# Two early loads on ScalarE's queue, an identity made on the chip, and products of zeros in more of TensorE's waits

## The chip, the cores and the metric

One Trainium2 chip, all 8 NeuronCores; each core works alone on its own part of the sequence, and no core waits for another. The time is the device time of one execution in microseconds, that of the slowest core. Cores 0 to 3 are one die, cores 4 to 7 the other.

## The reference, cut to what matters

```python
xn = _layernorm(x, axis=-1)                       # x: (4, 512, 128)
x = x + attention(xn, Wqkv, Wout, head_scales, head_dirs)   # "main": causal, 8 heads of 16
      + ffn(xn, wqkv, ...)                                  # "win": two layers
# one layer of ffn:
h = shift_token(x)                 # second half of the features comes from the token before
q, k, v = split(h @ wqkv)          # 8 heads of 64, 512 columns each
q = l2norm(q) * qs; k = l2norm(k) * ksc
q, k = rotary_xpos(q, k)           # cos, sin and a scale of each position
o = local_attention(q, k, v)       # windows of 64, with the window before
x = x + o @ wo
h = shift_token(x); h = layernorm(h); a, g = split(h @ w1 + b1)
x = x + (a * gelu(g)) @ w2 + b2
```

## The kernel before, in words

Each core holds 512 token rows of one batch (4 tiles of 128 rows) and gives out 320 of them. The work is a list of named steps (`ORDER`, lines 205 to 232), written out by hand. Every engine walks the same list and issues only its own share of each step, so the list fixes the order on each engine; semaphores order the engines among themselves. `@b` after a step is its PSUM bank, `/D` or `/A` moves its elementwise part to VectorE or ScalarE.

**The start.** All 13 input tensors are loaded by SyncE's DMA queue, in the order of the `load` steps (function `load`, line 817): load 0 is `xi`, the first token tile together with a 128x128 f32 identity (128 KB); load 1 is `xtok`, the other three token tiles (192 KB); load 2 is the query third of the windowed layer's weights (`Wf`, 256 KB); load 5 is `first` (217 KB), which holds the q and k scales, the rope factors of the first tile, and small constants; loads 3, 9 and 4 are the key third, the main branch's weights `Wm`, and the value third; loads 6, 8, 11 and 12 follow.

VectorE takes mean and variance of tile 0 (`stats 0`, line 1081), then of the other three (`stats 1`), and only then normalizes tile 0 (`xn 0`, line 1092); GpSimd makes the reciprocal root between them (`rsx`, line 926). TensorE transposes the normalized tiles against the identity (`xT`, line 1322), VectorE and ScalarE copy the result to `xs` (L1107, L977). Then `qkv 0 0` (queries of tile 0, needs load 2), `xT 1`, `qkv 0 1` (needs load 3), `mqkv 0` (main queries, needs `xcopy 1`, ScalarE's copy at L629). VectorE goes in order: `xn 1`, `neg 0` (L1097, which needs `first`), `tables 0 0` (L645), the `xcopy 0` copies (L775), `rope 0 0` (L1178), the upper copy of `xT 1` (L1107), and only behind that can ScalarE's `xcopy 1` run, which releases `mqkv 0`. From `mqkv 0` on TensorE has a long run of projections (mostly `qkv`, 128x512 f32 products) before the attention steps.

**Zeros.** `zeros(n)` (line 1304) issues n bf16 products of a tile of zeros, 128x512 each, into the bank `acc`, which nothing reads before `mpv`. Nine are issued at the very start and two right after `xT 0`. `zeros` waits for nothing; on TensorE everything behind them in program order stands behind them.

**ScalarE and GpSimd at the start.** ScalarE begins with a load of its function table (L962) and has its first activation at `xT 0`. GpSimd begins with five small sets of memory (L910 to L918), four of which TensorE waits for, and then waits for `rsx 0`.

Of the kernel before, what the change touches and what calls it, by code (L numbers as in the profile page):

```python
# [20 lines left out]
U16 = mybir.dt.uint16  # L21
ALU = mybir.AluOpType
# [3 lines left out]
P = 128  # L26
# [230 lines left out]
         "mmax", "mmaxT", "mexp", "mden")  # L257
BANKS = 7

ZEROS = (9, 2)  # L260


CENTRE, DEN = range(2)
# [18 lines left out]
def constants(second):  # L282

    f32 = np.zeros((N_F32, P, P), np.float32)
    m = np.zeros((N_BF16, P, P), np.float32)
    k, n = np.arange(P)[:, None], np.arange(P)[None, :]
    m[IDENTB] = k == n
    f32[CENTRE] = (k == n) - 1.0 / D
    f32[DEN] = k == 32 * (n // 32) + MD
    m[CAUS] = np.where(n <= k, 0.0, NEG)  # L290
    m[CAUST] = np.where(n >= k, 0.0, NEG)
    i = k % WIN
    win = np.where(np.where(n < WIN, n >= i, n - WIN <= i), 0.0, NEG)
    m[WINB] = np.where(k < WIN, np.roll(win, WIN, axis=1), win)
    m[WINX] = np.roll(m[WINB], WIN, axis=0)
    m[WINF] = win if second else np.where(n < WIN, NEG, win)
    m[WINP] = np.where(n % WIN <= i, 0.0, NEG)
    f = np.float32
    half = np.arange(0, FD, 2).astype(f)
    t = (np.arange(T) if second else np.maximum(np.arange(T) - PAD, 0)).astype(f)  # L300
    freqs = t[:, None] * (f(1.0) / f(10000.0) ** (half / f(FD)))[None, :]
    base = (half + f(0.4 * FD)) / f(1.4 * FD)
    scale = base[None, :] ** ((t - T // 2) / f(WIN // 2))[:, None]
    cos, sin, scale = (a.astype(f) for a in (np.cos(freqs), np.sin(freqs), scale))
    rope = np.stack([cos * scale * f(QK_SCALE), sin * scale * f(QK_SCALE), cos / scale, sin / scale]).astype(f)


    stack_rows = np.ones((KM - KPAD + KMAX - KPAD, MH, T), np.float32)
    stack_rows[0:2] = 0
    if not second:  # L310
        stack_rows[0, :, :P] = stack_rows[0, :, 6 * WIN:7 * WIN] = NEG
    stack_rows[1, :, LAST:] = NEG
    stack_rows[KM - KPAD + 1] = 0
    stack_rows[KM - KPAD + 1, :, P:2 * P] = 1
    pair = rope[:, PAD:PAD + WIN].reshape(2, 2, WIN, HALF).transpose(0, 2, 1, 3).reshape(P, 2, HALF)
    rope = rope[:, C0:].reshape(2, 2, NTW, P, HALF).transpose(3, 2, 0, 1, 4)
    rope[:WIN, 0, 0] = rope[WIN:, 0, 0]
    return np.eye(P, dtype=np.float32), f32.transpose(1, 0, 2), bf16_bits(m).transpose(1, 0, 2), pair, rope, bf16_bits(stack_rows)


def build(nc, x_first, x_rest, x_rows, Wqkv, wqkv, in_first, in_after, rope, layers, tail, consts, masks, stack_rows, out):
# [31 lines left out]
    with ExitStack() as ctx:  # L353
# [8 lines left out]

        cf = sb("cf", [P, N_F32, P])
        cb = sb("cb", [P, N_BF16, P], BF16)
        xi = sb("xi", [P, 2, D])
        identf, identb = xi[:, 1, :], cb[:, IDENTB, :]
        zero = sb("zero", [P, 1, P], BF16)
        Wm = sb("Wm", [P, 3 * D])

# [97 lines left out]
        s_vpe = sem("x_var_eps")  # L467
        s_halo = sem("halo_cleared")
        s_zero = sem("zeros_set")
        s_rsx = sem("x_rstd")  # L470
        s_rows_in = sem("stack_rows_in")
        s_mm0 = sem("main_max_rest_cleared")
# [331 lines left out]
        def rows_plus_bias(eng):  # L804
# [3 lines left out]
            for j in range(NCK):  # L808
                at = xres[0:CHUNKS[j][2], slots(j), :]
                eng.tensor_tensor(at, at, b2row[0:CHUNKS[j][2], :].rearrange("p (a d) -> p a d", a=1)  # L810
                                  .to_broadcast([CHUNKS[j][2], CHUNKS[j][1], D]), ALU.add).then_inc(s_rows, 1)

        block = ctx.enter_context(nc.Block())

        @block.sync
        def _(sp):
            def load(sp, k):

                if k == 0:
                    sp.dma_start(xi[:, :, :], x_first).then_inc(s_x[0], 16)  # L820
                elif k == 1:
                    sp.dma_start(xtok[:, :, :], x_rest).then_inc(s_x[1], 16)
                elif k < 5:
                    w = k - 2
                    sp.dma_start(Wf[:, 0, INNER * w:INNER * (w + 1)], wqkv[0, :, INNER * w:INNER * (w + 1)])\
                        .then_inc(s_wf[w], 16)
                elif k == 5:
                    sp.dma_start(first[:, :], in_first).then_inc(s_first, 16)
                elif k == 6:
                    sp.dma_start(rp[:, :, :, :, :], rope).then_inc(s_rope_rest, 16)  # L830
                elif k == 8:
                    sp.dma_start(after[:, :], in_after).then_inc(s_after, 16)
                elif k == 9:
                    sp.dma_start(Wm[:, :], Wqkv).then_inc(s_main, 16)
                elif k == 11:
                    sp.dma_start(cb[:, :, :].bitcast(U16), masks).then_inc(s_masks, 16)
                elif k == 12:
                    sp.dma_start(stk[KPAD:KM, :, :].bitcast(U16), stack_rows[0:KM - KPAD]).then_inc(s_rows_in, 16)
                    sp.dma_start(stq[KPAD:KMAX, :, :].bitcast(U16), stack_rows[KM - KPAD:, :, 0:OWN]).then_inc(s_rows_in, 16)
                elif k < 15:  # L840
                    l = k - 13
                    sp.dma_start(lay[:, l, :], layers[l]).then_inc(s_lay[l], 16)
                elif k == 15:
                    sp.dma_start(cf[:, :, :], consts).then_inc(s_consts, 16)
                elif k == 16:
                    sp.dma_start(Wf[:, 1, :], wqkv[1]).then_inc(s_wf1, 16)
                elif k == 17:
                    sp.dma_start(tl[:, :, :], tail).then_inc(s_tail, 16)
                else:
                    assert k == 18  # L850
                    for j in range(NCK):
                        sp.dma_start(xres[0:CHUNKS[j][2], slots(j), :], rows_of(x_rows, j)).then_inc(s_xr, 16)

            def stacks(w, p, sem_, n):

                sp.wait_ge(sem_, n)
# [5 lines left out]
            for st in steps:  # L862
                kind = st[0]

                if kind == "mqkv" and st[1] < 2:
                    stacks(st[1], 0, *ready("part0", st[1]))
                elif kind == "split":
                    w = st[1]
                    stacks(w, 1, s_p1, w + 1)
                    stacks(w, 2, s_p2, w + 1)  # L870
                elif kind == "load":
                    load(sp, st[1])
                elif kind == "mmaxT":

                    sp.wait_ge(s_mmT, 1)
                    for i in range(2):
                        sp.dma_start(stq[KMAX:KM, :, P * i:P * i + P], mmT[N_MAX * i:N_MAX * (i + 1), :])\
                            .then_inc(s_mst, 16)
                    for a in range(2):
                        sp.dma_start(stq[KMAX:KM, a:MH:2, 2 * P:OWN],  # L880
                                     mmT[2 * N_MAX:3 * N_MAX:2, WIN * a:WIN * a + WIN]).then_inc(s_mst, 16)
                elif kind == "v":

                    n = st[1]
                    l, t = tile_of(n)
                    i = t - TILE0
                    sp.wait_ge(*ready("v", n))
                    if i:
                        if l:
                            sp.wait_ge(done["pv"], valued(n - NTW))  # L890
                        sp.dma_start(ve[0:WIN, i, :, :], va[0:WIN, i, :, :]).then_inc(s_ve[i], 16)
                    if i + 1 < NTW:
                        if l:
                            sp.wait_ge(done["pv"], valued(n - NTW + 1))
                        if not packed(n):
                            sp.dma_start(ve[WIN:P, i + 1, :, :], va[WIN:P, i, :, :]).then_inc(s_ve[i + 1], 16)
                        else:
                            for a in range(2):
                                sp.dma_start(ve[WIN:P, 1, FH // 2 * a:FH // 2 * (a + 1), :], vp[WIN * a:WIN * a + WIN, :, :])\
                                    .then_inc(s_ve[1], 16)  # L900
                elif kind == "out":
                    j = st[1]
                    sp.wait_ge(s_yo, j + 1)
                    sp.dma_start(rows_of(out, j), yo[0:CHUNKS[j][2], slots(j), :]).then_inc(s_out, 16)
# [2 lines left out]
        @block.gpsimd  # L907
        def _(pool):

            pool.memset(mhalf[:, :], -0.5).then_inc(s_pset, 1)  # L910
            pool.wait_ge(s_pset, 1)
            pool.memset(mean1[:, :], 1.0 / D).then_inc(s_pset, 1)
# [41 lines left out]
        def _(act):  # L954
# [4 lines left out]
            def table(name):  # L959

                if tables[-1:] != [name]:
                    act.preload_act_table_set(name)  # L962
                    tables.append(name)

            table(EXP_LOG)
            for st in steps:
                kind = st[0]
# [332 lines left out]
        def _(pe):  # L1300
# [6 lines left out]
                    mm(acc[:, :], zero[:, 0, :], zero[:, :, :].to_broadcast([P, 4, P]))  # L1307

            pe.wait_ge(s_zero, 1)
            zeros(ZEROS[0])  # L1310
            pe.wait_ge(s_x[0], 16)
            pe.wait_ge(s_pset, N_PSET)
            for st in steps:
                kind = st[0]
                if kind in FILLS:
                    wait_emptied(pe, st)
                if kind == "xT":
# [3 lines left out]
                        pe.wait_ge(s_xn, x_slots(g).start + k + 1)  # L1321
                        i = pe.transpose(o[:, P * k:P * k + P], xn[:, t, :], identf)
                    i.then_inc(done[kind], 1)
                    zeros(0 if g else ZEROS[1])
                elif kind == "mqkv":
                    pe.wait_ge(s_main, 16)
                    if st[1] == 1:
# [344 lines left out]
```

## Time and profile before

| | |
|---|---|
| Time, median of 3 runs | 96.56 us (95.44, 96.56, 97.01) |
| Profiled execution, its own time | 95.78 us |
| Span of its slowest core (core 5) | 94.0 us |
| Spans of the other cores | 91.1 to 92.7 us |
| TensorE busy, slowest core | 84.6 us (90%) |
| VectorE / ScalarE / GpSimd busy | 76.1 / 56.8 / 33.7 us |
| Chain that ended last, by engine | PE 58%, DVE 17%, DMA 7%, issue 5%, POOL 4%, ACT 4% |

The engines are called PE (TensorE), PEld (its weight loads), DVE (VectorE), ACT (ScalarE), POOL (GpSimd) and SP (SyncE); SPq is SP's DMA queue. The busy share is a mean over the whole span; the first 18 us look different from the rest, and they are where the change lies. The granted clock of TensorE is given as a share of its full 2.4 GHz. A small table of spans for each core comes first among the rows below, because the time is that of the slowest core alone.

### The profile page before, as it was taken

The page shows a single profiled execution, that of the slowest core. Times are in us where ns is not written, and L with a number is a line of the kernel's source. Part 1 is how long each engine was busy: PE and PEld are TensorE (multiplying, and loading weights), DVE is VectorE, ACT ScalarE, POOL GpSimd, SP SyncE. Part 2 cuts the span into 40 slices and gives each one's busy share as a digit, 9 for nine tenths or more (in the row PEclk, how much of TensorE's full clock was granted, in tenths as well). Part 3 has the DMA queues.
Part 4 walks back from the last instruction along what each step waited for, and adds up shares of the span by engine and source line. Part 5 has one row for each costly group of instructions (what it writes and reads, how often), then busy time and mean ns, then how long its engine had stood idle before and what let it go on. Part 6 is the DMA issues. An engine that isn't in the chain of part 4 may idle for free.

```text
span 94.0 us, 2492 instructions; the slowest of 8 cores (91.1 to 94.0 us)
## 1 busy us (share of the span) xinstructions
PE 84.6 (90%) x846; PEld 59.4 (63%) x846; DVE 76.1 (81%) x187; ACT 56.8 (60%) x176; POOL 33.7 (36%) x44
## 2 busy tenths in 40 slices
PE   5928999999767899998997999999999999999990
PEld 2214263463344588867985865667679768999980
DVE  0269997896999998995677799999999999944751
ACT  5004434858469859364540798999999892508520
POOL 4131003793966904833020047276543400032000
PEclk9998557999999999999999999999999999999999
DMA  1979704596461399200000002860003200000002
GB/s 52 131 178 292 263 8 102 141 133 60 113 145 31 69 290 396 112 0 7 0 0 0 0 6 56 183 274 5 7 3 75 71 7 0 0 7 0 0 0 70
DMA packets 5436, 7.73 MB, mean 82 GB/s; under 512 B 731, under 2 KB 4203, under 8 KB 5419
## 3 DMA queue, kind: packets, MB, share of 16 engines
q1 hardware_dynamic: 5424, 7.58, 31.9%
q8 instruction: 7, 0.11, 0.6%
q14 instruction: 5, 0.04, 0.2%
HBM read 5.07 MB, written 0.16 MB: 56 GB/s over the span
## 4 chain that ended last, share of the span: by engine, by line
PE 58%; DVE 17%; DMA 7%; issue 5%; POOL 4%; ACT 4%; SPq 1%; DVEq 0%; ACTq 0%; POOLq 0%
PE ps L1302 47%; DMA first<-in_first 7%; DVE turns L1178 5%; POOL turns L668 4%; PE ps L1422 4%; PE ps L1376 4%; DVE mmx L1271 4%; PE acc L1302 3%; DVE ss L1146 3%; ACT L962 1%; DVE turns L659 1%; ACT sq L1011 1%; ACT gl L1042 1%; DVE xa L1222 1%; ACT xT L629 1%
## 5 line engine op out<-in xcount | busy, mean ns | idle before, releaser
L1302 PE MATMUL ps<-Wf,xs 128*64 128x128 f32 (+1 forms) x60 | 18.5, 467 | 1.4 <-DVE xs L1260 0.6
L668 POOL TENSOR_TENSOR turns<-turns,rn 128x512 f32<-128x512 f32 (+1 forms) x10 | 10.5, 1062 | 15.1 <-DVE rn L1164 14.9
L1027 ACT ACTIVATE pw<-ps,wmx 128x128 f32<-128x128 f32 (+1 forms) x40 | 13.9, 376 | 0.2
L1178 DVE TENSOR_TENSOR turns<-ps,rt 128x1024 f32<-128x1024 f32 (+1 forms) x10 | 11.3, 1165 | 0.3 <-ACT sq L1011 0.2
L1302 PE MATMUL ps<-cb 128*128 128x128 bf16 (+5 forms) x72 | 11.1, 258 | 0.0
L1302 PEld LDWEIGHTS ps<-Wf,xs 128*64 128x64 f32 (+1 forms) x60 | 6.7, 170 | 5.3 <-issue 3.9
L1011 ACT ACTIVATE sq<-ps 128x512 f32<-128x512 f32 (+1 forms) x11 | 6.2, 574 | 5.2 <-PE ps L1302 5.2
L659 POOL TENSOR_TENSOR turns<-turns 128x512 f32<-128x512 f32 x6 | 7.7, 1276 | 4.7 <-DVE turns L1178 4.7
L1027 ACT ACTIVATION_READ_ACCUMULATOR pw<-ps,wmx 128x1 f32 x40 | 8.8, 221 | 0.0
L1271 DVE TENSOR_REDUCE mmx<-ps 128x1 f32<-128x448 f32 (+2 forms) x14 | 8.7, 639 | 0.0
L946 POOL TENSOR_TENSOR rl<-vl,mhalf 128x2 f32<-128x2 f32 (+1 forms) x4 | 2.5, 630 | 17.1 <-DVE vl L1230 17.1
L1376 PE MATMUL ps<-xi,turns 128*128 128x128 f32 x42 | 6.5, 279 | 1.4 <-POOL turns L668 1.4
L1302 PE MATMUL ps<-hc,lay 128*128 128x192 f32 (+3 forms) x48 | 7.7, 305 | 0.0
L1050 ACT ACTIVATE pm<-ps 128x512 f32<-128x512 f32 (+1 forms) x16 | 7.5, 571 | 0.0
L629 ACT ACTIVATE pT<-ps 128x512 f32<-128x512 f32 x8 | 4.6, 602 | 4.9 <-PE ps L1422 4.9
L1249 DVE SCALAR_TENSOR_TENSOR gl<-ps,first,gl 128x192 f32<-128x192 f32 (+3 forms) x12 | 4.6, 382 | 2.9 <-ACT gl L1042 2.5
L1302 PEld LDWEIGHTS ps<-cb 128*128 128x128 bf16 (+2 forms) x72 | 5.4, 101 | 2.3 <-issue 2.0
L1204 DVE TENSOR_REDUCE wmx<-ps 128x4 f32<-128x512 f32 (+2 forms) x12 | 6.5, 572 | 0.4 <-PE ps L1302 0.4
L1376 PEld LDWEIGHTS ps<-xi,turns 128*128 128x128 f32 x42 | 4.5, 141 | 3.6 <-issue 1.9
L1146 DVE TENSOR_REDUCE ss<-sq 128x8 f32<-128x512 f32 (+1 forms) x11 | 6.7, 651 | 0.0
L737 POOL TENSOR_TENSOR pw<-pw,wrec 128x512 f32<-128x512 f32 (+1 forms) x6 | 5.8, 968 | 2.4 <-DVE wrec L1211 2.4
L1042 ACT ACTIVATE gl<-ps,first 128x192 f32<-128x192 f32 (+3 forms) x12 | 4.7, 393 | 3.2 <-PE ps L1302 2.9
(132 smaller groups left out, 187.0 us busy)
## 6 DMA issues: line engine op xcount, KB each, us to landing
lay<-in_layers SPq DMA_DIRECT2D x2, 789.0 KB, 5.5
ve<-va SPq DMA_DIRECT2D x7, 128.0 KB, 2.4
Wf<-in_wqkv SPq DMA_DIRECT2D x3, 256.0 KB, 6.5
stk<-part SPq DMA_DIRECT2D x6, 128.0 KB, 4.1
Wf<-in_wqkv SPq DMA_DIRECT2D x1, 768.0 KB, 6.9
stq<-part SPq DMA_DIRECT2D x6, 80.0 KB, 3.5
after<-in_after SPq DMA_DIRECT2D x1, 224.0 KB, 7.3
cb<-in_masks SPq DMA_DIRECT2D x1, 224.0 KB, 7.4
```

The source lines that it names most:

```text
L659: eng.tensor_tensor(cos, cos, sin[:, :, ::-1, :], ALU.add)\
L668: eng.tensor_tensor(qk[:, b, hs, :], qk[:, b, hs, :], rn[:, b, hs].rearrange("p (h a) -> p h a", a=1).to_broadcast([P, hs.stop - hs.start, ...
L737: eng.tensor_tensor(at, at, wrec[:, b, blocks(a)].rearrange("p (c a) -> p c a", a=1).to_broadcast([P, NP, k]), ALU.mult).then_inc(made_by( ...
L1011: act.activation(sq[:, n % 2, hs, :], bank(st)[:, 0:FD * (hs.stop - hs.start)] .rearrange("p (h d) -> p h d", d=FD), ACT.Square)\
L1027: act.activation(at, src[:, keys_of(n) * c:keys_of(n) * (c + 1)], ACT.Exp, bias=wmx[:, b, k:k + 1], accum_out=wsum[:, b, k:k + 1]).then_in ...
L1050: act.activation(pm[:, k, 0:exp_width(k)], bank(st)[:, 0:exp_width(k)], ACT.Exp).then_inc(s_pm, 1)
L1146: dve.tensor_reduce(ss[:, b, hs], sq[:, b, hs, :], AX.X, ALU.add).then_inc(s_ss, 1)
L1178: dve.tensor_tensor(turns[:, b, :, hs, :], raw.rearrange("p (k h d) -> p k h d", k=1, d=FD).to_broadcast([P, 2, many, FD]), rope_table(n, ...
L1204: dve.tensor_reduce(wmx[:, b, k:k + e], src, AX.X, ALU.max, negate=True).then_inc(s_wmx, 1)
L1271: dve.tensor_reduce(mmx[:, to:to + n], src, AX.X, ALU.max, negate=True).then_inc(s_mmx, 1)
L1302: return pe.matmul(o, a, b, start=start, stop=stop)
L1376: i = pe.transpose(o[:, P * c:P * c + P], qk[:, n % 2, h:h + 2, :].rearrange("p h d -> p (h d)"), identf)
```

## The change

Four edits. Loads 2 and 5 are issued by ScalarE, ahead of its table load, and no longer by SyncE. Load 0 shrinks to the token tile (64 KB), and GpSimd makes the f32 identity with a memset and an `affine_select`, ahead of all its other work; TensorE waits for it before the first transpose. The zeros at the start become 13, the two behind `xT 0` go. And 21 more are issued ahead of the waits of nine named steps.

```diff
-ZEROS = (9, 2)
+ACT_LOADS = (2, 5)
+FIRST_ZEROS = 13
+ZEROS = {("qkv", 0, 0): 3, ("qkv", 0, 1): 2, ("mqkv", 0): 5, ("qkv", 2, 2): 3, ("ropeT", 1, 0): 1, ("ropeT", 1, 1): 2,
+         ("score", 1): 2, ("ropeT", 2, 0): 1, ("ropeT", 2, 1): 2}
...
-        xi = sb("xi", [P, 2, D])
-        identf, identb = xi[:, 1, :], cb[:, IDENTB, :]
+        xi = sb("xi", [P, 1, D])
+        eye = sb("eye", [P, P])
+        identf, identb = eye[:, :], cb[:, IDENTB, :]
...
-                elif kind == "load":
+                elif kind == "load" and st[1] not in ACT_LOADS:
                     load(sp, st[1])
...
         @block.gpsimd
         def _(pool):
+            pool.memset(eye[:, :], 0.0).then_inc(s_eye, 1)
+            pool.wait_ge(s_eye, 1)
+            pool.affine_select(eye[:, :], eye[:, :], [[-1, P]], ALU.not_equal, 1.0, base=0, channel_multiplier=1).then_inc(s_eye, 1)
             pool.memset(mhalf[:, :], -0.5).then_inc(s_pset, 1)
...
+            for k in ACT_LOADS:
+                load(act, k)
             table(EXP_LOG)
...
             pe.wait_ge(s_zero, 1)
-            zeros(ZEROS[0])
+            zeros(FIRST_ZEROS)
             pe.wait_ge(s_x[0], 16)
             pe.wait_ge(s_pset, N_PSET)
+            pe.wait_ge(s_eye, 2)
             for st in steps:
                 kind = st[0]
+                zeros(ZEROS.get(st, 0))
                 if kind in FILLS:
                     wait_emptied(pe, st)
...
-                    zeros(0 if g else ZEROS[1])
```

The function `load` moves out of SyncE's block, unchanged, so that both engines can call it.

## Rows read from the trace of the kernel before

**Rows 1.** Spans and mean granted clock of the cores, three of the eight.
```profile
core 1: 91.1 us, clock 1.000
...
core 3: 92.7 us, clock 0.982
...
core 5: 94.0 us, clock 0.963
```

**Rows 2.** Chain that ended last, core 5: start, length, what.
```profile
2.11 6.30 DMA first<-in_first
```

**Rows 3.** Windows of core 5: engines busy, PEclk, DMA share, GB/s.
```profile
5.01:6.75 1.74, 0.00 (x1) 0.03 (x1) 1.41 (x8) 0.00 (x0) 0.32 (x1) 1.00 0.77 187
...
8.44:11.48 3.04, 2.55 (x6) 0.68 (x4) 2.84 (x11) 1.40 (x6) 0.00 (x0) 0.51 0.89 305
11.48:17.69 6.21, 6.21 (x14) 3.31 (x15) 5.15 (x15) 3.21 (x8) 1.37 (x2) 0.69 0.27 67
17.69:94.00 76.31, 70.23 (x810) 53.33 (x807) 64.65 (x144) 50.47 (x161) 29.73 (x32) 1.00 0.27 68
```

**Rows 4.** Windows of core 0 over the same work.
```profile
10.97:15.30 4.33, 4.33 (x14) 2.32 (x15) 4.13 (x13) 3.09 (x8) 1.18 (x2) 1.00 0.30 79
15.30:92.10 76.80, 70.26 (x809) 53.29 (x807) 65.27 (x146) 50.43 (x161) 29.93 (x32) 1.00 0.31 69
```

**Rows 5.** Timeline of core 5: start, length, engine, instruction, idle before it.
```profile
0.99 4.02 PE L1302 MATMUL acc<-zero 128*128 128x512 bf16 x9 [0.99 <-DVE zero L1061]
...
1.79 0.10 POOL L918 MEMSET mmx<- 128x4 f32 x1
...
5.12 0.68 DVE L1081 BATCH_NORM_STATS2 bst<-xtok 128x6 f32<-128x128 f32 x3 [0.93 <-DMA xtok<-in_x_rest]
...
6.26 0.34 DVE L1092 TENSOR_SCALAR xn<-xi,bag,rsx 128x128 f32<-128x128 f32 x1
...
6.90 0.59 PE L1302 MATMUL acc<-zero 128*128 128x512 bf16 x2
...
8.21 0.70 PE L1322 MATMUL ps<-xi,xn 128*128 128x128 f32 x3
...
8.44 0.20 DVE L1097 TENSOR_SCALAR first<-first 128x64 f32<-128x64 f32 x1
```

**Rows 6.** Timeline of core 0: the same steps, and the first main product.
```profile
7.94 0.20 DVE L1097 TENSOR_SCALAR first<-first 128x64 f32<-128x64 f32 x1 [0.44 <-DMA first<-in_first]
...
8.79 1.13 PE L1302 MATMUL ps<-Wf,xs 128*128 128x512 f32 x2 [0.72 <-DMA Wf<-in_wqkv]
...
10.97 0.45 PE L1302 MATMUL ps<-xT,Wm 128*128 128x256 f32 x1 [1.06 <-ACT xT L629]
```

**Rows 7.** Windows of core 5 in half microseconds; the last figure is GB/s.
```profile
3.00:3.50 0.50, 0.50 (x2) 0.15 (x1) 0.01 (x1) 0.00 (x0) 0.00 (x0) 1.00 1.25 260
...
4.00:4.50 0.50, 0.50 (x3) 0.10 (x1) 0.16 (x2) 0.00 (x0) 0.15 (x1) 1.00 0.34 8
...
5.50:6.00 0.50, 0.00 (x0) 0.00 (x0) 0.47 (x4) 0.00 (x0) 0.00 (x0) 1.00 1.21 301
```

**Rows 8.** Timeline of core 1: both token tiles' statistics, GpSimd's root, the first transpose.
```profile
3.63 0.68 DVE L1081 BATCH_NORM_STATS2 bst<-xtok 128x6 f32<-128x128 f32 x3
3.83 0.56 POOL L926 TENSOR_TENSOR rsx<-vpe,mhalf 128x1 f32<-128x1 f32 x1 [1.94 <-DVE vpe L1087]
...
5.26 0.44 PE L1322 MATMUL ps<-xi,xn 128*128 128x128 f32 x1 [0.24 <-DVE xn L1092]
```

**Rows 9.** Groups by line and form, POOL of core 5: count, busy, mean ns.
```profile
L659 POOL TENSOR_TENSOR turns<-turns 128x512 f32<-128x512 f32 x1 | 1.3, 1285 | 0.0
...
L914 POOL MEMSET mv<- 128x512 f32 x1 | 0.5, 524 | 0.1
```

**Rows 10.** Timeline of core 0, TensorE: waits ahead of later steps.
```profile
21.80 1.13 PE L1302 MATMUL ps<-Wf,xs 128*128 128x512 f32 x2 [0.65 <-ACT va L629]
...
28.80 0.63 PE L1376 MATMUL ps<-xi,turns 128*128 128x128 f32 x4 [0.37 <-POOL turns L668]
```

More of the change, by code:

```diff
@@ L317, in constants @@
     rope[:WIN, 0, 0] = rope[WIN:, 0, 0]
-    return np.eye(P, dtype=np.float32), f32.transpose(1, 0, 2), bf16_bits(m).transpose(1, 0, 2), pair, rope, bf16_bits(stack_rows)
+    return f32.transpose(1, 0, 2), bf16_bits(m).transpose(1, 0, 2), pair, rope, bf16_bits(stack_rows)
 def build(nc, x_first, x_rest, x_rows, Wqkv, wqkv, in_first, in_after, rope, layers, tail, consts, masks, stack_rows, out):
@@ L469, in build @@
         s_zero = sem("zeros_set")
+        s_eye = sem("identity_set")
         s_rsx = sem("x_rstd")
@@ L811, in rows_plus_bias, with load @@
                                   .to_broadcast([CHUNKS[j][2], CHUNKS[j][1], D]), ALU.add).then_inc(s_rows, 1)
+        def load(eng, k):
+            if k == 0:
+                eng.dma_start(xi[:, :, :], x_first).then_inc(s_x[0], 16)
+            elif k == 1:
+                eng.dma_start(xtok[:, :, :], x_rest).then_inc(s_x[1], 16)
+            elif k < 5:
+                w = k - 2
+                eng.dma_start(Wf[:, 0, INNER * w:INNER * (w + 1)], wqkv[0, :, INNER * w:INNER * (w + 1)])\
+                    .then_inc(s_wf[w], 16)
+            elif k == 5:
+                eng.dma_start(first[:, :], in_first).then_inc(s_first, 16)
+            elif k == 6:
+                eng.dma_start(rp[:, :, :, :, :], rope).then_inc(s_rope_rest, 16)
+            elif k == 8:
+                eng.dma_start(after[:, :], in_after).then_inc(s_after, 16)
+            elif k == 9:
+                eng.dma_start(Wm[:, :], Wqkv).then_inc(s_main, 16)
+            elif k == 11:
+                eng.dma_start(cb[:, :, :].bitcast(U16), masks).then_inc(s_masks, 16)
+            elif k == 12:
+                eng.dma_start(stk[KPAD:KM, :, :].bitcast(U16), stack_rows[0:KM - KPAD]).then_inc(s_rows_in, 16)
+                eng.dma_start(stq[KPAD:KMAX, :, :].bitcast(U16), stack_rows[KM - KPAD:, :, 0:OWN]).then_inc(s_rows_in, 16)
+            elif k < 15:
+                l = k - 13
+                eng.dma_start(lay[:, l, :], layers[l]).then_inc(s_lay[l], 16)
+            elif k == 15:
+                eng.dma_start(cf[:, :, :], consts).then_inc(s_consts, 16)
+            elif k == 16:
+                eng.dma_start(Wf[:, 1, :], wqkv[1]).then_inc(s_wf1, 16)
+            elif k == 17:
+                eng.dma_start(tl[:, :, :], tail).then_inc(s_tail, 16)
+            else:
+                assert k == 18
+                for j in range(NCK):
+                    eng.dma_start(xres[0:CHUNKS[j][2], slots(j), :], rows_of(x_rows, j)).then_inc(s_xr, 16)
         block = ctx.enter_context(nc.Block())
@@ L816, in _ @@
         def _(sp):
[L817 to L852, printed above, removed]
             def stacks(w, p, sem_, n):
@@ L1650 @@
         rows = x[b] if second else np.concatenate([np.zeros((PAD, D), x.dtype), x[b, :OWN]])
-        eye, consts, masks, rope_pair, rope, stack_rows = constants(second)
+        consts, masks, rope_pair, rope, stack_rows = constants(second)
         x_tiles = rows.reshape(NT, P, D).transpose(1, 0, 2)
-        args = (np.stack([x_tiles[:, X_TILES[0][0]], eye], 1), x_tiles[:, X_TILES[1]], rows[PAD:T], by_dim(inputs["L0_attn_Wqkv"]),
+        args = (x_tiles[:, X_TILES[0]], x_tiles[:, X_TILES[1]], rows[PAD:T], by_dim(inputs["L0_attn_Wqkv"]),
                 inputs["L0_ffn_wqkv"], np.concatenate([scales[0], rope[:, 0].reshape(P, -1), small], 1),
```

## The prediction

> **What bounds the kernel now.** I read the spans of the cores first, since the time is that of the slowest. Core 5 ends at 94.0 us and the other seven at 91.1 to 92.7, and core 5's mean clock is the lowest [rows 1]. The profiled execution took 95.78 us, so 1.8 us lie around the span; the sum below is made against 94.0 and 95.78, and the median of the runs, 96.56, is 0.8 above that.
>
> Next the chain of waits of core 5, for the place where it differs. It runs through the landing of `first`, [rows 2], and from 11.48 us through TensorE, which is then busy for 6.21 us without a gap [rows 3]. The windows tell what these are: from 8.44 to 11.48 the clock granted is 0.51 of full, thus the lower level of 1.2 GHz, and from 11.48 to 17.69 it is 0.69, a mixture [rows 3]. Core 0 does the same run of products, same 14 instructions, in 4.33 us at full clock [rows 4]. So low clock costs core 5 1.88 us. After that the cores agree: 76.31 us to the end on core 5, 76.80 on core 0 [rows 3, 4]. What can be won lies ahead of this block: how early the first main product (`mqkv 0`) starts, and at which clock.
>
> Why the clock fell there: TensorE's first nine zeros end at 5.01, and nothing runs until 6.75, 1.74 us with 0.00 busy [rows 3]. Then come a transpose, two zeros, `qkv 0 0` and `xT 1`, and about 8.5 the clock falls. Core 0 has the same gap only from 5.01 to 5.90 and keeps it. Core 3 lost clock too, briefly (0.982).
>
> What sets the start of `mqkv 0`: on core 5 `xtok` is in at 5.12, VectorE's statistics of it hold back `xn 0` until 6.26, and `mqkv 0` starts at 11.48, 6.36 behind 5.12 [rows 5, 3]. On core 0 there is a wait of 0.44 us for `first` besides, and from its end at 7.94 to `mqkv 0` at 10.97 it is 3.03; on core 5 from 8.44 it is 3.04 [rows 6, 5]. So `mqkv 0` starts 3.04 us behind the later of two things: the landing of `first`, and the end of `xn 1`.
>
> **The change part by part.** *Loads 2 and 5 on ScalarE's queue.* SyncE issues a load about every 0.47 us, and `first` is its fourth, at 2.11 [rows 2]. As ScalarE's second it goes out at about 1.2, 0.9 earlier, and SyncE's loads 3, 9, 4, 6, 8, 11 and 12 (two DMAs) each go out 0.94 earlier, having lost two predecessors. Worth: the wait for `first`, 0.44 us on core 0, about 0 on core 5, where `xn 1` ended just then. The wait for the key weights ahead of `qkv 0 1` (0.72 on core 0) is not on the chain: TensorE waits 1.06 more behind it [rows 6]. ScalarE's table load comes some 0.86 later; its first activation reads the first transpose, which the earliest core has at 5.26 [rows 8], so that is covered up to there; a microsecond beyond would be a microsecond on `qkv 0 0`.
>
> *The price of it.* `xtok` no longer has the DMA engines to itself. From 3.0 to 3.5 us they move 260 GB/s on core 5, then nearly nothing for a microsecond (8 GB/s from 4.0 to 4.5), then 301 [rows 7]. Cores 1 and 6 have the same hole at the same place. `xi` and `xtok` are 320 KB before, and mostly fit in ahead of the hole; core 5 is where some of `xtok` did not (5.12, against 3.63 on core 1 [rows 5, 8]). After, they are 256 KB, but the 256 KB of query weights are issued in the same moment as `xi`. If the two queues share evenly, 512 KB have to pass, 2.0 us at some 250 GB/s, and the end of `xtok` falls in the hole on every core. Bounds: 3.6 (core 1, undisturbed), and 5.12 plus the whole hole, about 1.5 to 2, so 7. I take 5.3, core 5's value plus 0.2, because a tail that misses the hole's start lands behind it wherever it began. That is 0.2 us later than on the slowest core now, and 0.2 to 1.7 later than on the others, which have that much room below core 5.
>
> *Identity by GpSimd.* A memset of 128x128 is a quarter of the 128x512 one of 0.52, 0.13 us [rows 9]. The trace has no `affine_select`; its nearest rows are the small memset of 0.10 [rows 5] and the costliest GpSimd instruction of the start, 1.29 us for 128x512 [rows 9]. With 128 columns I take 0.5. GpSimd's own sets end at 1.89 [rows 5], so they end at about 2.6 then; it is first needed at 3.83 on the earliest core [rows 8]. The cover is 1.9 us for both together, the cost nothing; each microsecond beyond the cover is paid once, by `xn 0`. `xi` is 64 KB less, which is in the sum above.
>
> *Zeros, the start.* Thirteen in place of nine. They cost 0.427 each (4.02 in rows 5 for nine) at 1.2 GHz, and half, 0.21, once the clock is up. On core 5 the nine end at 5.01 and the next two take 0.59 with their tail, so the clock came up in between [rows 5]: the other four take 0.85 to 1.7 and end by 5.9 to 6.7, and `xn 0` is made at 6.26 to 6.60 [rows 5]. So they delay nothing there, or 0.1. On core 1 the clock was still low at 5.26 (a transpose of 0.44 [rows 8]); thirteen would end at 0.99 + 5.55 = 6.54, 1.3 later than its `xT 0`. It is the earliest core by 1.7 to 2.9 us and `xtok` comes later, so this stays below the slowest. Cost on the slowest: 0.
>
> *Zeros in the waits.* Three ahead of `qkv 0 0` where two were: 0.2 us at most, and the wait for the copies of `xT 0` covers part of it; `rope 0 0`, which reads the result, has `xn 1`, `neg 0`, the tables and the copies in front of it on VectorE. Two (0.43) and five (1.07) ahead of `qkv 0 1` and `mqkv 0`: on core 5 `xT 1` starts at 8.21 and needs 0.55 at full clock [rows 5]; then 0.43, 1.13 for `qkv 0 1` [rows 6], 1.07: 11.39, against 11.48 when the operand was ready. They fit by 0.1. Later, three, one, two, two, one and two, 11 in all: the gaps are 0.65 for three (0.64), and 0.37 and more for two (0.43) [rows 10], so these exceed by 0.06 at two or three places. I take 0.2 in all; the bounds are 0 (all covered) and 1.3 (six uncovered, each 0.21). `acc` is free then, and nothing waits for them but what is behind them on TensorE.
>
> *Sum on the slowest core.* 94.0 - 1.88 (clock) + 0.2 (`xtok`) + 0.2 (zeros) = 92.5. That is 1.5 below 94.0, so 94.3 for a profiled execution; the runs were 0.8 above it, and I take most of that over: the forecast is 95.2 us.
>
> **The rivals.** *The tiles come early* (17%). If the DMA engines give the small first tiles their turn, `xtok` lands at 3.6 to 4.5 as on the undisturbed cores, `first` is never waited for, and the slowest core starts `mqkv 0` at 10.9, ending 0.6 earlier: 91.9 us of span, 94.5. For it: 64 KB less ahead of `xtok`, and its 3.63 on core 1 [rows 8]. Against: weights in the same moment.
>
> *The weights hold up both tiles* (13%, the other side). The hole comes when the first packets of `Wf` are read, at 3.0 us; if they cause it, they now cause it at 1.8, under `xi` and `xtok`. Worst place: VectorE's first statistics. Then `xtok` lands up to 2.1 us later than 5.12, and `mqkv 0` starts at 13.6; 92.5 - 0.2 + 2.1 = 94.4, and with the longer gap behind the 13 zeros (5.9 to 8.8) the clock falls again, one more microsecond at least: 95.4, 1.4 above today: 98.0. From `xtok` at 6.8 on it is a loss. The Trainium skill, *DMA: Bandwidth & Descriptors*, section *Queues, rings and completion order*, says that each DMA engine takes turns between the queues that have work for it, a packet at a time; here no row has two queues at work, so it is this rival's way, and the forecast's 512 KB.
>
> *The clock still falls* (14%). Then zeros cost double: two and five ahead of `mqkv 0` are 3.0 us rather than 1.5. From 8.9 on core 5: 0.85 + 2.1 + about 1.6 (the clock returns under them) = 13.4, then full speed: 94.4 and more, thus 96.9.
>
> *GpSimd's select is slow* (3%). Needed from 3.8 to 5; if it took 6 us, `xn 0` would start near 8.9 rather than 6.26, 95.1 of span, 97.8. The Trainium skill, *GPSIMD Engine Reference*, section *Instruction dispatch*, has a load of code of about 6 us at the first call of a freshly loaded kernel; none of the GpSimd rows here shows such a gap, though none is a select. *Nothing happens* (3%): waits as before, 96.5.
>
> **How the numbers follow.** The forecast has 50%, 94.6 to 95.9. The likeliest is 95.2. The range is 94.2 to 97.5: it takes in the early tiles, the fallen clock, and half of the held-up tiles. Two per cent, about what a measurement of this kernel can tell, is below 94.63 or above 98.49. Faster than that: most of the early tiles, and a sixth of the forecast's, 24%. Slower: a third of the held-up tiles, 5%. Within: 71%.
>
> **What would show it.** Right: clock 1.00 on all cores from 7 us on, the block behind `mqkv 0` at 4.3 us on all, all spans within 1.5 us of each other; `xtok` statistics at about 5.2 on all cores; no wait for `first` at L1097. Wrong: `xtok` at 4.3 or earlier; any core with 0.5 in a window behind 8 us; a GpSimd row over 2 us; `mqkv 0` released by the zeros and not by L629. The prediction is wrong altogether if the spans of cores 0 to 7 rise together, which would be the x tiles, or if the slowest core is slow behind 18 us, which no step here touches.

## The result, and the profile after

The changed kernel is slower: 98.57 us median of 4 runs (97.46 to 107.29), against 96.06 for the kernel before on the same chip (4 runs, 95.44 to 97.01). The ratio is 1.0256, with a 95% interval of 1.0195 to 1.0316. Two of the four executions were slow ones, of 107.29 us (a whole die at a clock of 0.83 to 0.87) and 99.39 us, and the ratios and the counts of cores below leave such executions out. The forecast was 95.2 us, in a range of 94.2 to 97.5. The profiled execution took 97.46 us, its slowest core 95.7.

The spans of all cores of the changed kernel, with the mean clock granted:

```profile
core 0: 95.7 us, clock 0.981
core 1: 93.9 us, clock 0.979
core 2: 92.6 us, clock 1.000
core 3: 95.3 us, clock 0.982
core 4: 92.9 us, clock 1.000
core 5: 94.6 us, clock 0.982
core 6: 95.2 us, clock 0.979
core 7: 94.0 us, clock 1.000
```

Every core is later than 92.5, and five have lost clock where two had. This is the pattern that the prediction named for the token tiles: all spans rise together (core 5, the slowest before, only from 94.0 to 94.6). Core 0's timeline has the rows that answer to [rows 5]:

```profile
0.74 0.40 ACTq L828 DMA_DIRECT2D Wf<-in_wqkv  x1
...
0.99 5.73 PE L1314 MATMUL acc<-zero 128*128 128x512 bf16 x13 [0.99 <-DVE zero L1073]
...
1.17 0.46 ACTq L831 DMA_DIRECT2D first<-in_first  x1
1.18 0.29 POOL L919 TENSOR_SCALAR_AFFINE_SELECT eye<-eye 128x128 f32<-128x128 f32 x1 [0.24 <-POOL eye L917]
1.18 0.42 SPq L825 DMA_DIRECT2D xtok<-in_x_rest  x1
...
2.48 0.10 POOL L928 MEMSET mmx<- 128x4 f32 x1
...
7.48 0.68 DVE L1093 BATCH_NORM_STATS2 bst<-xtok 128x6 f32<-128x128 f32 x3 [2.88 <-DMA xtok<-in_x_rest]
...
9.11 0.30 PE L1336 MATMUL ps<-eye,xn 128*128 128x128 f32 x1 [2.39 <-DVE xn L1104]
...
10.62 0.19 DVE L1109 TENSOR_SCALAR first<-first 128x64 f32<-128x64 f32 x1
...
12.91 0.62 ACT L636 ACTIVATE xT<-ps 128x192 f32<-128x192 f32 x3 [0.60 <-DVE xs L1119]
...
13.87 1.24 PE L1314 MATMUL acc<-zero 128*128 128x512 bf16 x5
...
14.95 0.76 PE L1314 MATMUL ps<-xT,Wm 128*128 128x256 f32 x4
```

`xtok`, issued at 1.18 as before, is in at 7.48 and not at 5.12. VectorE waits 2.88 us for it. Thirteen zeros end at 6.72, the first transpose comes at 9.11, so the hole in TensorE's work is 2.39 us, longer than the 1.74 of [rows 3]. `first` is waited for no longer: L1109 has no wait. GpSimd's select takes 0.29 us and its sets end at 2.58.

The windows of core 0 after that, to compare with [rows 3] and [rows 4]; columns as there:

```profile
9.11:10.62 1.51, 1.51 (x10) 0.96 (x12) 1.14 (x6) 0.27 (x1) 0.57 (x1) 0.82 0.84 300
10.62:14.95 4.33, 4.33 (x17) 2.23 (x15) 3.96 (x16) 1.98 (x6) 0.00 (x0) 0.67 0.06 22
14.95:19.30 4.35, 4.35 (x16) 2.33 (x15) 3.95 (x11) 2.87 (x8) 1.47 (x2) 1.00 0.23 56
19.30:95.70 76.40, 72.10 (x820) 54.07 (x818) 64.56 (x144) 50.48 (x161) 29.63 (x32) 1.00 0.29 70
```

From `neg 0` at 10.62 to `mqkv 0` at 14.95 TensorE is busy all the time, at 0.67 of full clock: it works off zeros and `qkv 0 1`, and `mqkv 0` stands behind them, though its operand was ready at 13.53 (L636, 12.91 and 0.62). That stretch was 3.03 and 3.04 us before, and is 4.33. The slowest core against the slowest core adds up: `mqkv 0` at 14.95 against 11.48 is +3.47, of which +2.18 is `neg 0` (10.62 against 8.44) and +1.29 the low clock ahead of `mqkv 0`; the projections behind `mqkv 0` take 4.35 against 6.21, so 1.86 of what core 5 lost before is won back, and the rest of the kernel takes 0.09 longer (76.40 against 76.31). 3.47 - 1.86 + 0.09 = 1.70, the measured 95.7 - 94.0.

On core 2, with the clock kept, all fits: `neg 0` at 9.08, `mqkv 0` at 12.11, 3.03 apart as the prediction had it.

```profile
9.08:12.11 3.03, 2.87 (x15) 1.33 (x13) 2.83 (x12) 1.52 (x6) 0.00 (x0) 1.00 0.37 124
```

### The profile page after: what moved, and what is told of

Same layout as the page of the kernel before. It is cut to its first block, busy times and chain, and to the rows that moved or that the text cites. A ratio compares the mean times of both kernels' runs of the same rounds, so it can differ in the third digit from the quotient of the medians.

```text
span 95.7 us, 2542 instructions; the slowest of 8 cores (92.6 to 95.7 us)
## 1 busy us (share of the span) xinstructions
PE 88.0 (92%) x869; PEld 61.4 (64%) x869; DVE 75.9 (79%) x187; ACT 56.9 (59%) x176; POOL 34.1 (36%) x46
## 2 busy tenths in 40 slices
DMA packets 5436, 7.67 MB, mean 80 GB/s; under 512 B 731, under 2 KB 4203, under 8 KB 5419
## 4 chain that ended last, share of the span: by engine, by line
PE 59%; DMA 14%; DVE 11%; ACT 5%; issue 4%; POOL 2%; SPq 2%; DVEq 0%; POOLq 0%; ACTq 0%
PE ps L1314 46%; DMA lay<-in_layers 7%; DMA xtok<-in_x_rest 7%; PE acc L1314 5%; DVE turns L1190 5%; PE ps L1435 3%; PE ps L1389 3%; DVE ss L1158 3%; POOL turns L675 2%; ACT L972 1%; PE ps L1336 1%; SPq L855 1%; ACT sq L1023 1%; ACT gl L1054 1%; ACT pw L1039 1%
## 5 line engine op out<-in xcount | busy, mean ns | idle before, releaser
L1314 PE MATMUL ps<-Wf,xs 128*64 128x128 f32 (+1 forms) x60 | 17.3, 458 | 0.6 <-DVE xs L1272 0.6
L1314 PE MATMUL acc<-zero 128*128 128x512 bf16 x34 | 12.2, 491 | 1.0 <-DVE zero L1073 1.0
L1314 PEld LDWEIGHTS acc<-zero 128*128 128x128 bf16 x34 | 3.9, 122 | 6.4 <-issue 4.6
L636 ACT ACTIVATE pT<-ps 128x512 f32<-128x512 f32 x8 | 4.6, 604 | 5.3 <-PE ps L1435 5.3
L1389 PE MATMUL ps<-eye,turns 128*128 128x128 f32 x42 | 6.5, 279 | 0.5 <-POOL turns L675 0.5
```

The lines of the kernel that those rows point to most:

```text
L1314: return pe.matmul(o, a, b, start=start, stop=stop)
L1389: i = pe.transpose(o[:, P * c:P * c + P], qk[:, n % 2, h:h + 2, :].rearrange("p h d -> p (h d)"), identf)
```

## The experiments

A number that recurs below is the start of `xtok`'s statistics on VectorE (the row at 5.12 in [rows 5]), as mean and range over the eight cores of the profiled execution. It is later than the tile's landing where VectorE was not waiting for the tile. Before it is 4.33 (3.63 to 5.12), after the change 6.72 (5.94 to 7.48).

**One part at a time.** Four kernels. Three theories: A, the loads on the second queue delay `xtok`; B, the loads are harmless, and the identity or the zeros make the loss; C, the zeros themselves stand in the way.

*Loads 2 and 5 on ScalarE's queue alone* (from the kernel before):

```diff
+ACT_LOADS = (2, 5)
...
+            for k in ACT_LOADS:
+                load(act, k)
             table(EXP_LOG)
```

> The kernel before with one part of the change alone: loads 2 and 5 on ScalarE's queue; the identity still comes with xi (128 KB), the zeros are the old nine and two. Theory A (the weights on a second queue take the DMA engines from xtok): xtok's statistics start at 6 to 8 us on every core, as in the changed kernel, against 3.6 to 5.1 before; the clock falls on several cores because TensorE idles longer behind its nine zeros; the time is 1.02 to 1.035 of before. Theory B (the GpSimd identity or the zeros made the loss, the loads are harmless): xtok near 4.3 and a ratio of 0.99 to 1.00.

Measured: 1.0233 (1.0178 to 1.0287); `xtok` at 6.75 (6.19 to 7.55). This part alone makes nearly the whole loss, with 9 and 2 zeros and the identity still loaded. Theory B falls.

*The identity by GpSimd alone*: `xi` of 64 KB, memset and `affine_select`, all loads on SyncE, old zeros.

```diff
-        xi = sb("xi", [P, 2, D])
+        xi = sb("xi", [P, 1, D])
+        eye = sb("eye", [P, P])
```

> The kernel before with the identity by GpSimd and xi of 64 KB, all loads on SyncE's queue, old zeros. Theory A: xtok's statistics start 0.1 to 0.4 us earlier than before (64 KB less ahead of them), and the time is 0.99 to 1.00. Theory B: xtok late, over 5.5 us, or xn 0 waits for GpSimd, and the ratio is over 1.01.

Measured: 1.002 (0.996 to 1.008), no difference. The smaller `xi` is in earlier (statistics at a mean of 2.85 against 3.33), but `xtok` is not: 4.68 (3.71 to 5.35). That part of theory A's expectation missed. 64 KB less ahead of it do not bring it in earlier.

*The zeros alone*, and *everything but the loads*:

```diff
-ZEROS = (9, 2)
+FIRST_ZEROS = 13
+ZEROS = {("qkv", 0, 0): 3, ("qkv", 0, 1): 2, ("mqkv", 0): 5, ...}
```

> The kernel before with the new zeros alone (13 at the start, 21 in waits), all loads on SyncE's queue, identity with xi. Theory A (zeros hold the clock as long as xtok is in by about 5.1): clock 1.00 on all cores until the last few microseconds, slowest span 92.0 to 92.8, ratio 0.98 to 0.99. Theory C (the zeros are themselves in the way): mqkv 0 starts behind the zeros and not behind ScalarE's copy, 0.3 us or more later than 3.04 behind neg 0, ratio 1.00 to 1.01.

> The changed kernel with loads 2 and 5 back on SyncE's queue: identity by GpSimd and the new zeros stay. Theory A: xtok's statistics at 3.5 to 5.0, no clock lost before the last microseconds, ratio to before 0.975 to 0.99, the best of the four. Theory C: 1.00 or above, with mqkv 0 released by the zeros.

Measured: zeros alone 0.9946 (0.991 to 0.9983), everything but the loads 0.9944 (0.9911 to 0.9978). The step is real and small, and smaller than expected: 0.98 to 0.99, and 0.975 to 0.99, stood above. Theory C falls, as neither is a loss. Four of the spans with the zeros alone:

```profile
core 1: 91.2 us, clock 0.996
core 2: 92.0 us, clock 1.000
...
core 5: 92.6 us, clock 1.000
...
core 7: 92.5 us, clock 1.000
```

No core loses clock early: none of the 192 core spans of these two kernels has a mean clock of 0.985 or less; of 448 of the kernel before, 100 have. But the cores that kept their clock are no faster with the zeros: 91.74 us in the mean against 91.61 on the same chip. So the zeros cost about 0.1 us where they are not needed. And the slowest core's mean span, 92.42 against 92.84 on that chip, moves by 0.42 us and not by 1.88: in 7 of 56 executions of the kernel before no core loses clock at all, and in the others another core is often close behind the one that does.

**Which of the two loads?** Now theory A was split: A1, bytes on the second queue share with `xtok`; A2, a second queue as such is the trouble; A3, `first` alone is.

```diff
-ACT_LOADS = (2, 5)
+ACT_LOADS = (2,)
```

> The changed kernel with load 2 (256 KB) alone on ScalarE's queue, load 5 back on SyncE's. Theory A1 (every byte that the second queue moves while xtok is in flight delays it): xtok's statistics between those of the kernel with no load there (3.96 to 5.25) and with both (5.9 to 7.5), near 5.3 to 6; ratio 1.00 to 1.015. Theory A2 (a second queue as such costs, whatever is in it): 6 to 7.5 as with both, ratio 1.02 or more.

```diff
-ACT_LOADS = (2, 5)
+ACT_LOADS = (5,)
```

> The changed kernel with load 5 (first, 217 KB) alone on ScalarE's queue, load 2 back on SyncE's. Theory A1: as with load 2 alone, a little less (217 KB): xtok at 5 to 5.8, ratio 1.00 to 1.01. Theory A2: 6 to 7.5. A third way (A3: it is load 5 that hurts, because its packets meet those of xtok in the slow stretch from 3.5 us on): 6 or later here, and near 5 with load 2 alone.

Measured: load 2 alone 0.995 (0.9919 to 0.9982), `xtok` at 4.74 (4.30 to 5.20); load 5 alone 0.9969 (0.994 to 0.9998), `xtok` at 4.85 (4.38 to 5.40). Both harmless: A2 and A3 fall. A1 as it stood falls too, since it wanted each to cost its share. Either one with `xtok` comes to 512 or 473 KB counted from `xi`; both together to 729.

Why both count in full is to be read from the packets of each queue. In the changed kernel `q10` is ScalarE's queue: it has 288 packets and 0.48 MB in the whole execution, which is loads 2 and 5, a packet for each of their 128 rows and some very small ones. `q1` is SyncE's. Core 0, whole execution, then from 2.0 to 3.5 us, then from 3.5 to 6.5:

```profile
q10 hardware_dynamic: 288, 0.48, 2.2%
...
q10 hardware_dynamic: 136, 0.26, 61.2%
q1 hardware_dynamic: 149, 0.08, 28.0%
...
q1 hardware_dynamic: 140, 0.20, 53.1%
q10 hardware_dynamic: 136, 0.21, 39.0%
```

The queues move nearly the same number of packets, not of bytes. A row of `xi` is 0.5 KB and a row of load 2 is 2 KB, so while 64 KB of `xi` pass, most of the 256 KB of load 2 pass too. Then the 128 rows of `xtok` (1.5 KB) alternate with the 128 rows of `first` (1.7 KB). With one load alone there, `xtok` has the engines to itself once `xi` is through.

*The two DMAs behind the table load*, meant to issue them later:

```diff
-            for k in ACT_LOADS:
-                load(act, k)
             table(EXP_LOG)
+            for k in ACT_LOADS:
+                load(act, k)
```

> The changed kernel with ScalarE's table load ahead of its two DMAs, so that they are issued at about 2.0 and 2.5 us and no longer at 0.74 and 1.17, behind both x tiles. Theory A1: xtok goes out first again, statistics at 4 to 5.3, clock kept, ratio 0.985 to 1.00. Theory A2: still 6 or later, ratio 1.02.

Measured: 1.0245 (1.0186 to 1.0303), `xtok` at 6.31 (5.57 to 6.92). The edit did not do what it was meant to do. ScalarE's rows of core 0's timeline:

```profile
0.74 1.28 ACT L972 ACT_TABLE_LOAD   x1 [0.74 <-PEq L1672]
0.77 0.38 ACTq L828 DMA_DIRECT2D Wf<-in_wqkv  x1
1.18 0.46 ACTq L831 DMA_DIRECT2D first<-in_first  x1
```

The DMAs go out at 0.77 and 1.18, while the table is still loading. So this is nearly a second measurement of the changed kernel, and agrees with it; it says nothing about issuing later.

*More zeros at the start*, 22 in place of 13, to take the fallen clock out of the loss:

```diff
-FIRST_ZEROS = 13
+FIRST_ZEROS = 22
```

> The changed kernel with 22 zeros at the start and no longer 13, so that TensorE stays busy until about 8 us. xtok stays late, 6 to 7.5. If the fallen clock costs 1.3 us on top of the late tiles, as core 0's 14.95 against 10.62 + 3.04 says, the clock stays up on most cores, and the time is about 1.3 us below the changed kernel: ratio 1.01 to 1.015. If the clock adds nothing on the path: 1.025 as before, or more, since late zeros stand ahead of xT 0 on early cores.

Measured: 1.0136 (1.0097 to 1.0174), `xtok` at 6.45; no core of any execution lost clock. Core 0 gives a pair, since its `xtok` is at 7.48 here as well, and its `neg 0` at 10.62:

```profile
0.99 7.10 PE L1314 MATMUL acc<-zero 128*128 128x512 bf16 x22 [0.99 <-DVE zero L1073]
9.11 0.30 PE L1336 MATMUL ps<-eye,xn 128*128 128x128 f32 x1 [1.02 <-DVE xn L1104]
...
10.62 0.18 DVE L1109 TENSOR_SCALAR first<-first 128x64 f32<-128x64 f32 x1
...
13.65 0.67 PE L1314 MATMUL ps<-xT,Wm 128*128 128x256 f32 x2 [0.16 <-ACT xT L636]
```

13.65 against 14.95: the fallen clock cost this core 1.30 us, as expected. About half of the net loss of 2.6% is left (1.4%) when the clock stays up. Split by kernels of one chip, the late tile costs 1.9% (1.0136 against 0.995 with load 2 alone there) and the fallen clock 1.1% (1.0245 against 1.0136); the zeros give half a per cent back.

**What is the slow stretch?** [rows 7] show nearly no traffic between 4.0 and 4.5. In the kernel with everything but the loads, SyncE now waited for `xtok` before it issued anything more:

```diff
+                    if st[1] == 2:
+                        sp.wait_ge(s_x[1], 16)
                     load(sp, st[1])
```

> The kernel of all loads on SyncE with the GpSimd identity and the new zeros, but SyncE waits for xtok's landing before it issues load 2 and all behind it, so that the x tiles have the DMA engines to themselves. Theory H1 (the hole from 3.3 to 5 us comes whatever is read): some cores still have xtok's statistics at 4.5 to 5.2. Theory H2 (it comes from the bytes read behind the x tiles, the weights): xtok at 3.3 to 3.9 on every core, and a hole shows later, behind the first weights. The time is worse either way, since load 2 goes out 2 us later: ratio 1.01 to 1.03.

Measured: 1.022 (1.0154 to 1.0287), `xtok` at 4.45 (3.52 to 4.96). Even with only 256 KB asked for, `xtok` comes at 4.36 to 4.96 on six cores. H2 falls: the weights do not cause the stretch. Windows of core 4 of this kernel, where nothing else is issued until `xtok` has landed at 4.96:

```profile
2.50:3.00 0.50, 0.50 (x2) 0.15 (x1) 0.00 (x0) 0.00 (x0) 0.07 (x1) 1.00 1.69 120
3.00:3.50 0.50, 0.50 (x2) 0.15 (x1) 0.43 (x2) 0.00 (x0) 0.00 (x0) 1.00 0.03 9
3.50:4.00 0.50, 0.50 (x3) 0.20 (x2) 0.20 (x2) 0.00 (x0) 0.11 (x1) 1.00 0.03 12
4.00:4.50 0.50, 0.50 (x3) 0.22 (x2) 0.00 (x0) 0.00 (x0) 0.45 (x1) 1.00 0.56 209
```

9 and 12 GB/s for a microsecond with the tile only partly in, then 209. On core 0 of the changed kernel the slow stretch is longer and shallower:

```profile
3.00:3.50 0.50, 0.50 (x2) 0.15 (x1) 0.00 (x0) 0.00 (x0) 0.00 (x0) 1.00 1.09 374
3.50:4.00 0.50, 0.50 (x3) 0.20 (x2) 0.09 (x1) 0.00 (x0) 0.00 (x0) 1.00 1.71 208
4.00:4.50 0.50, 0.50 (x3) 0.23 (x2) 0.43 (x3) 0.00 (x0) 0.00 (x0) 1.00 0.48 62
...
5.50:6.00 0.50, 0.50 (x2) 0.15 (x1) 0.00 (x0) 0.00 (x0) 0.00 (x0) 1.00 0.74 114
```

374 GB/s from 3.0 to 3.5, 208 in the next half microsecond, then 62 to 155 until 6.5. What has not passed by 4 us crawls on this core, and of `xtok` and `first` a good part has not.

**Bytes, or the number of DMAs?** From the changed kernel, as are the two edits after it:

```diff
-ACT_LOADS = (2, 5)
+ACT_LOADS = (5, 6)
```

> The changed kernel with loads 5 and 6 (217 and 128 KB) on ScalarE's queue and load 2 on SyncE's behind xtok. What is now in dispute is why one load there is harmless (xtok's statistics at a mean of 4.74 and 4.85 with 512 and 473 KB issued beside or ahead of the end of xtok, 4.68 with 256 KB) and two are not (6.7 with 729 KB). Theory D1 (a limit of bytes: some 500 KB pass before a slow stretch that starts near 3.5 us, and what of xtok is left then crawls through it, shared with the other queue): here 601 KB, xtok at a mean of 5.2 to 6.2, ratio 1.00 to 1.015. Theory D2 (two DMAs on the second queue are the trouble, whatever their size): 6.5 or later, ratio 1.02 or more. If xtok is below 5.0, the limit lies above 601 KB.

Measured: 1.0101 (1.0038 to 1.0163), `xtok` at 5.96 (5.06 to 6.54). Two DMAs with 345 KB: between one load and the pair of 473. In order of the KB issued on either queue up to `xtok`'s turn, `xtok`'s mean is 4.68 (256, everything but the loads), 4.85 (473), 4.74 (512), 5.96 (601), 6.72 (729). It is flat up to some 500 KB and then rises by 1.6 to 2 us in the next 217; two other kernels with 729 KB have 6.31 and 6.45, so single values scatter by 0.4. D1 forecast 5.2 to 6.2 and fits; D2 wanted 6.5 or later, which the kernels with 729 KB hardly reach, so this run alone parts the two weakly, and the run with three loads below more strongly.

**xtok on the second queue**, alone and ahead of the two loads:

```diff
-ACT_LOADS = (2, 5)
+ACT_LOADS = (1,)
```

> The changed kernel with load 1 (xtok, 192 KB) on ScalarE's queue in place of loads 2 and 5. It is issued at 0.74 and not 1.18, next to xi, and SyncE's load 2 follows at 1.18. By theory A1 xtok now shares with xi and from 2.2 us on with load 2; 0.44 us gained against at most half of the bytes: statistics at 3.6 to 5, ratio 0.985 to 1.00. If the weights behind xi take its turns, 5 to 6 and 1.00 to 1.01.

```diff
-ACT_LOADS = (2, 5)
+ACT_LOADS = (1, 2, 5)
```

> The changed kernel with loads 1, 2 and 5 on ScalarE's queue, thus xtok ahead of the two; SyncE's queue has xi, then loads 3, 9, 4. Theory D1: while xtok is in flight only xi and a part of load 3 share with it, some 450 KB, and loads 2 and 5 stand behind it on its own queue: statistics at 3.9 to 4.6 as with xtok alone on that queue, clock kept, ratio 0.985 to 1.00. Theory D2 (loads 2 and 5 on that queue hurt wherever they stand): 6 or later and 1.02.

Measured: `xtok` alone there 0.9919 (0.9885 to 0.9954), `xtok` at 4.14 (3.78 to 4.45). This is the lowest ratio of all, though its interval overlaps those of the zeros alone and of everything but the loads. VectorE waits for `xtok` on no core; it comes to the tile when it is done with `xi`. `xtok` itself takes 2.6 to 3.3 us from its issue at 0.74, and lands at 3.3 to 4.0. With loads 2 and 5 behind it, `xtok` is as early, 4.15 (3.89 to 4.50), as D1 said and D2 did not; but the time is 1.0104 (1.0034 to 1.0173), and there the expectation missed. The wait has moved, as core 3 shows:

```profile
4.05 0.67 DVE L1093 BATCH_NORM_STATS2 bst<-xtok 128x6 f32<-128x128 f32 x3
...
9.70 0.20 DVE L1109 TENSOR_SCALAR first<-first 128x64 f32<-128x64 f32 x1 [2.43 <-DMA first<-in_first]
```

`first`, now third on ScalarE's queue and beside loads 3 and 9 on the other, lands at about 9.7 and holds up `neg 0` by 2.43 us.

## Why the prediction was wrong

**The step that failed** is the price of the second queue, 0.2 us for `xtok`. It measured 2.4 us (mean 6.72 against 4.33; 7.48 against 5.12 on the slowest cores). The working counted 512 KB to pass ("if the two queues share evenly"): `xi`, `xtok`, and load 2. That is even sharing of bytes. The queues alternate packet by packet (136 and 149 packets, 0.26 and 0.08 MB, on core 0), so the small rows of `xi` already take most of load 2 with them, and `xtok` then meets load 5, which went out at 1.17, at the same moment as `xtok` (1.18): 729 KB. Where only 512 KB had to pass the estimate holds: the kernel with load 2 alone there has `xtok` at 4.74, 5.20 on its latest core. The further mistake was to take the slow stretch as something that a transfer falls behind once and has then paid for ("lands behind it wherever it began"). On core 0 it is a stretch of low rate: 0.41 MB pass from 3.5 to 6.5, 137 GB/s, at which the 217 KB left out cost an estimated 1.6 us. The top of the working's own bounds, 7, was nearer than the 5.3 taken from them.

The rule cited beside the second rival (the Trainium skill, *DMA: Bandwidth & Descriptors*, *Queues, rings and completion order*: engines take turns between queues) agrees with the trace, as the packets show. Taken packet by packet it makes 729 KB of these loads, and not the 512 KB that the prediction drew from it. With both loads there, `xtok` took 4.7 to 6.3 us from issue to landing; with `xtok` on its own queue and load 2 on the other, 2.6 to 3.3. The Trainium skill, *DMA: Bandwidth & Descriptors*, *Issuing engines are not separate DMA queues*, says that issuing from several engines saves only the issue time. For a single transfer the trace differs. In the kernel with `xtok` alone on ScalarE's queue, `xtok` was issued 0.44 us earlier and also took 0.5 less to land (2.96 in the mean against 3.48 with everything on SyncE's queue), as it alternated with `xi` in place of standing behind it. `xi` paid for it, 2.78 against 2.19.

**The rival that came nearest**, the weights hold up both tiles, had the sign, the place and nearly the time (98.0) at 13%. Of its cause one half was wrong: the hole is there without the weights. The other half, queues that take turns, is what happened, and both tiles were held up: `xi` is 0.93 us later in the mean than the same 64 KB with all loads on SyncE's queue (3.89 against 2.96), and `xtok` 2.04 (6.72 against 4.68).

**The clock.** That it can fall when TensorE waits longer was right: 2.39 us of hole on core 0, and the clock fell behind it, and 22 zeros kept it up. The length of the hole does not decide by itself: in the changed kernel core 6 waited 1.85 us and lost its clock, core 7 waited 3.46 and kept it. The prediction gave the fall as a rival with 14%, apart from the late tile; the two are one case, as the late tile makes the wait. The gain of 1.88 us was read rightly from one execution, but is what one core loses in some executions; with the zeros alone it is 0.54% (0.17 to 0.9), 0.5 us. Sizing it from the slowest core of one profile was the second error, and would have left the forecast 0.3 too low even with `xtok` on time: 0.9944 of 96.06 is 95.5. Two sums of the prediction are also off by 0.1: 94.3 and most of 0.8 is at most 95.1, not 95.2, and the slow select comes to 97.7, not 97.8.

**Right**: the 3.04 us from `neg 0` to `mqkv 0` (3.03 on core 2 after); that five zeros ahead of `mqkv 0` just fit at full clock; that zeros cost double at low clock (the two ahead of `qkv 0 1` took 1.06 us on core 0, and 0.60 with the clock kept); the zeros' price, 0.2 taken and about 0.1 measured; GpSimd's identity at no cost (select 0.29 us for 0.5 taken, sets done at 2.58 for 2.6); the wait for `first` gone, though mostly because `xn 1` is later: `first` landed at 7.67 on core 0, against 7.94 before. The 6 us of the rival on GpSimd's first call (the Trainium skill, *GPSIMD Engine Reference*, *Instruction dispatch*) do not appear: the select starts 0.23 us behind the memset's end and takes 0.29.

**Open.** What makes the slow stretch from about 3 to 5 us, seen in every profiled execution, on some cores more than on others, is not settled. It comes with the tiles alone and with the weights early or late. Issuing loads 2 and 5 later on ScalarE was tried and not achieved; whether two queues are harmless once `xtok` is in is not shown. What, beside the length of the wait, decides whether a core loses its clock is open as well.

## What to carry to other kernels

Before moving a load to a second queue, count what passes before the transfer on the critical path has ended: what stands ahead of it on its own queue and, packet for packet, what the other queue holds meanwhile. Many small rows let the other queue's large rows through. Up to some 500 KB cost nothing here, the next 217 KB up to two microseconds. Move the critical transfer itself to the empty queue, and leave the bulk on the other; with loads 2 and 5 behind it there, the wait only moved to `first`. And a clock kept busy by products of zeros is lost again when a wait grows past them: size them by the wait that the rest of the change leaves, and read the gain from several executions, not from the slowest core of one.

## What the runs showed of the hardware

Two queues at work share the DMA engines by packets: 136 and 149 packets in 1.5 us of core 0, with 0.26 and 0.08 MB. A DMA issued by ScalarE behind a table load in program order is not held up by it: 0.77 us against a table load from 0.74 to 2.02. DMA rate is far from even at the start: with 256 KB asked for and nothing else, 9 and 12 GB/s in two half microseconds, ahead of 209 in the next. An `affine_select` of 128x128 f32 on GpSimd takes 0.29 us, a memset of the same size 0.21. A mean clock of 1.000 does not prove full speed: core 7 of the kernel with the loads alone reads 1.000, and its three transposes take 0.90 us, where 0.55 is the time at full clock. The counts of cores above are therefore lower bounds.
